# Deformable-convolution weights formed on chip for six of fourteen columns, with a new instruction order

## What was changed

The constant `expand` gets a third part that gives `px` without the column number of the partition. TensorE runs one more product for each sample (`px`), ScalarE copies it into column 0 of `c_w`, takes `|px - vx|` for the columns 5 down to 0, and forms the six hats in one `Relu`. Only the eight other columns are loaded from DRAM, for both samples by SyncE, and behind the load of the turned z. ScalarE issues no load of hats any more. ScalarE's first write to `c_w` waits until the third of seven pairs of d2 columns of the group before has been multiplied. All lists of steps (`PLAN`, `FROM`) are replaced: the number between groups goes from 60,897, with many single exceptions, to 56,819 throughout.

```diff
-    expand = np.zeros((128, 2, TAPS, HW), f)
+    expand = np.zeros((128, 3, TAPS, HW), f)
...
+            expand[at + 2, 2, k] = k % 3 - 1
...
-    "sync": {..., "f2": {5: 2, 6: 2}, "d2": {0: 2, 1: 1}, ...},
+    "sync": {..., "f2": {5: 2, 6: 2}, "d2": {1: 1, 2: 2}, ...},
...
-        def load_hats(eng, b, h, g):
-            if h == 0:
-                if g:
-                    filled(eng, "acc", g - 1, H)
+        def load_hats(sp, b, g):
+            if b == 0 and g:
+                filled(sp, "acc", g - 1, H)
...
-            lo, hi = VSPLIT[h].start * N, VSPLIT[h].stop * N
+            lo, hi = VSPLIT[1].start * N, VSPLIT[1].stop * N
...
 # TensorE, f2
+                if i == 4:
+                    tiles = [take(("px", b), g) for b in range(G)]
+                    wide = k128("expand").rearrange("p (x k) -> p x k", x=3)
+                    for b in range(G):
+                        mm(tiles[b][0:TV, 0:N], wide[half(b), 2, :], c_off[half(b), :])\
+                            .then_inc(R.filled(("px", b), g), 1)
 # TensorE, d2
+                    if part == 2:
+                        last.then_inc(c_free.sem, 1)
 # ScalarE, f2
                 if i == 4:
+                    if b == 0:
+                        if first(g):
+                            act.wait_ge(ranked, 1)
+                        else:
+                            act.wait_ge(c_free.sem, c_free.count(g - 1))
+                    filled(act, ("px", b), g)
+                    fn(c_w[b][:, 0, :], R.tile(("px", b), g)[0:TV, 0:N], ACT.Copy).then_inc(R.drained(("px", b), g), 1)
...
+                if i == 6:
+                    drained(act, ("px", b), g)
+                    near, along = c_w[b][:, VSPLIT[0], :], c_w[b][:, 0, :]
+                    for vx in reversed(range(VSPLIT[0].stop)):
+                        last = fn(c_w[b][:, vx, :], along, ACT.Abs, bias=-float(vx))
+                    last.then_inc(c_apart.sem, 1)
+                    act.wait_ge(c_apart.sem, c_apart.count(g, b + 1))
+                    fn(near, near, ACT.Relu, scale=-1.0, bias=1.0).then_inc(c_near.sem, 1)
 # ScalarE, d2
-                if i == 0:
-                    load_hats(act, 1, part, g)
 # VectorE, d2
-                    v.wait_ge(*hat_in[b][h].at(g))
+                    if h == 0:
+                        v.wait_ge(c_near.sem, c_near.count(g, b + 1))
+                    else:
+                        v.wait_ge(*hat_in[b].at(g))
 # SyncE, d2
-                if i == 0:
-                    load_hats(sp, 0, part, g)
-                else:
+                if i == 2:
+                    load_hats(sp, part, g)
+                if i == 1:
                     (load of the turned z)
```

More of the change, by code:

```diff
@@ L95, in shape_constants @@
             for k in range(TAPS):
-                expand[at + 2 * k, 0, k] = expand[at + 2 * k + 1, 1, k] = 1
+                expand[at + 2 * k, 0, k] = expand[at + 2 * k + 1, 1:, k] = 1
         at = b * MID + 2 * TAPS
         ground[at], ground[at + 1], ground[at + 2] = t // HW, t % HW, 1
-        expand[at, 0] = expand[at + 1, 1] = 1
+        expand[at, 0] = expand[at + 1, 1:] = 1
         for k in range(TAPS):
@@ L211 @@
 FROM = {
[L212 to L235, removed]
@@ L236 @@
-    "once": (84039,),
+    "n0": (0, 56819, 113638, 170457, 227276, 284095, 340914, 397733, 454552, 511371, 568190, 625009, 681828,
+        738647, 795466, 852285),
+    "c0": (0, 56819, 113638, 170457, 227276, 284095, 340914, 397733, 454552, 511371, 568190, 625009, 681828,
+        738647, 795466, 852285),
+    "n1": (0, 56819, 113638, 170457, 227276, 284095, 340914, 397733, 454552, 511371, 568190, 625009, 681828,
+        738647, 795466, 852285),
+    "s1": (0, 56819, 113638, 170457, 227276, 284095, 340914, 397733, 454552, 511371, 568190, 625009, 681828,
+        738647, 795466, 852285),
@@ new lines @@
+    "ta": (0, 56819, 113638, 170457, 227276, 284095, 340914, 397733, 454552, 511371, 568190, 625009, 681828,
+        738647, 795466, 852285),
+    "tb": (0, 56819, 113638, 170457, 227276, 284095, 340914, 397733, 454552, 511371, 568190, 625009, 681828,
+        738647, 795466, 852285),
+    "o1": (0, 56819, 113638, 170457, 227276, 284095, 340914, 397733, 454552, 511371, 568190, 625009, 681828,
+        738647, 795466, 852285),
+    "n2": (0, 56819, 113638, 170457, 227276, 284095, 340914, 397733, 454552, 511371, 568190, 625009, 681828,
+        738647, 795466, 852285),
@@ new lines @@
+    "f2": (0, 56819, 113638, 170457, 227276, 284095, 340914, 397733, 454552, 511371, 568190, 625009, 681828,
+        738647, 795466, 852285),
+    "d2": (0, 56819, 113638, 170457, 227276, 284095, 340914, 397733, 454552, 511371, 568190, 625009, 681828,
+        738647, 795466, 852285),
+    "n3": (0, 56819, 113638, 170457, 227276, 284095, 340914, 397733, 454552, 511371, 568190, 625009, 681828,
+        738647, 795466, 852285),
+    "k3": (0, 56819, 113638, 170457, 227276, 284095, 340914, 397733, 454552, 511371, 568190, 625009, 681828,
+        738647, 795466, 852285),
@@ L237 @@
+    "once": (0,),
 }
@@ L239 @@
     "tensor": (
[L240 to L249, removed]
@@ L250 @@
-        (297390,),
-        (300106, 300746, 302963),
-        (61968, 106689, 119060),
+        (18107,),
+        (61219, 62740, 65180, 68645, 75128, 75504, 81709, 86728, 92345, 116687),
+        (119560,),
+        (126758, 126758, 129434, 129434, 129434, 131211),
+        (137377, 141514, 143548, 144899),
+        (184866, 184866, 184866, 184866, 185904, 185904, 186112, 186306, 188088, 188088),
+        (194196, 195348, 201053, 201053),
+        (231056,),
+        (231678, 233199, 235086, 235086, 236551, 236846, 238391, 238603, 239651, 239651, 240033, 240033),
@@ L253 @@
+        (247651, 247651, 247651, 250217, 250217, 250217, 250217, 251016),
+        (256472,),
+        (287546, 288074, 297046),
+        (73905, 84093, 129177),
     ),
     "vector": (
[L255 to L268, removed]
+        (0, 18157),
+        (41123, 41141, 41268, 49519, 51759, 77912, 86619, 89984, 93220, 95807, 97253, 97636, 97826),
@@ new lines @@
+        (98110, 107434),
+        (108169, 118685, 126541, 126541),
+        (144326, 149546, 157046),
+        (157046, 164638, 167982, 167982, 169164, 170977, 172059, 176074, 176074, 178205, 178205, 178205, 178205,
+        178205, 178205, 178648, 178648, 182032),
+        (193285, 196485),
+        (206859, 211275, 211581),
+        (213978, 221343, 221442, 221808, 223995),
+        (237185, 237996, 238327, 239465, 250813, 251648),
+        (251648, 258275, 263044),
+        (296262, 306578),
@@ L269 @@
+        (11450, 33534, 35433, 54693, 84366, 95463, 108578, 113547, 113845, 121041, 137927, 143222, 143222, 145220),
     ),
@@ L271 @@
         (),
-        (58978, 99949, 99949, 106340, 107995, 110557, 111054, 111061, 111412),
+        (33450, 46453, 47763, 50449, 79178, 87037, 87108, 89112, 89499),
         (),
[L274 to L277, removed]
-        (),
-        (232855, 233787, 233787, 240369, 240369, 240369, 242214, 242214, 242460, 250581, 250581),
-        (264076, 264076, 292347, 292347, 292704),
-        (),
-        (295321, 304452, 304812, 340324, 352463, 352463),
-        (94516,),
+        (118374, 119221, 128408, 134156, 134156, 134168, 134168, 136925),
+        (143902, 145590),
+        (149218, 169742, 178707, 178707, 178707, 183927, 189536),
+        (201594, 202556),
+        (),
+        (203670, 203970, 204220, 209428, 209428, 209428, 219132, 219132, 223214, 227564, 229502, 238345, 239271),
+        (253259, 253259, 253259),
+        (),
+        (259391, 260104, 260104, 262671, 288698, 289625),
+        (115710,),
     ),
     "gpsimd": (
-        (102987,),
+        (12323,),
         (),
-        (183760,),
+        (117859,),
         (),
[L290 to L293, removed]
+        (128745, 133445, 134040, 145844),
+        (172618, 173901, 173901, 179952, 179952, 183525, 183645),
+        (184944, 185335, 187004, 188105),
+        (221602,),
         (),
         (),
-        (364618,),
+        (242646,),
         (),
-        (114468, 141637),
+        (76275, 124589),
     ),
     "sync": (
-        (545496,),
+        (176758,),
         (),
@@ L304 @@
         (),
-        (725433, 726423),
-        (745848, 745848),
-        (),
-        (),
-        (793133, 793133, 794662, 794662),
-        (795338, 799009, 801675),
-        (),
-        (966006,),
-        (545804, 576221),
+        (346562, 346562),
+        (400048, 400048),
+        (),
+        (),
+        (449009, 450811, 453564, 456508),
+        (456508, 456508, 456508),
+        (),
+        (557366,),
+        (177589, 177652),
     ),
@@ L583, in build @@
         hat_out = [landed(f"hat_out{b}") for b in range(G)]
-        hat_in = [[landed(f"hat_in{b}_{h}") for h in range(2)] for b in range(G)]
+        hat_in = [landed(f"hat_in{b}") for b in range(G)]
+        c_apart = sig("distances", G)
+        c_near = sig("hats_near", G)
+        c_free = sig("c_w_read")
```

(24 more changed lines are left out.)

## The computation

```python
offset = _conv3x3(out, off_w, off_b)
dy, dx = offset.reshape(B, 9, 2, H, W)[:, :, 0], ...[:, :, 1]
py = hh + ky + dy                 # ky, kx in -1, 0, 1
px = ww + kx + dx
val = v00*wy0*wx0 + v01*wy0*wx1 + v10*wy1*wx0 + v11*wy1*wx1   # bilinear, zero outside
out = einsum('bckhw,ock->bohw', val, w.reshape(Co, C, 9))
```

## Where the time went without the edit

| quantity | value |
|---|---|
| median of three runs | 1134.95 us (1133.67 to 1144.43) |
| profiled execution: time, span | 1137.99 us, 1135.9 us |
| TensorE (PE) busy | 949.5 us, 84% |
| VectorE (DVE) busy | 766.0 us, 67% |
| ScalarE (ACT) busy | 552.7 us, 49% |
| GpSimd (POOL) busy | 355.2 us, 31% |
| DMA bytes | 123.31 MB, mean 109 GB/s |
| granted TensorE clock | 0.87 of full speed |

### One profiled run, no edit

One profiled execution on the slowest core, in us unless ns is written; L12 is line 12 of the kernel. 1 busy time (PEld: TensorE's weight loads), 2 busy tenths in 40 slices (PEclk: granted clock), 3 DMA queues, 4 the chain that ended last, 5 costly groups with the idle time before them and its releaser, 6 DMA issues.

```text
span 1135.9 us, 19270 instructions
## 1 busy us (share of the span) xinstructions
PE 949.5 (84%) x7176; PEld 651.0 (57%) x7176; DVE 766.0 (67%) x2047; ACT 552.7 (49%) x1155; POOL 355.2 (31%) x320
## 2 busy tenths in 40 slices
PE   3779798998889898989889898989898998867534
PEld 2546476665656565756566665656575665545222
DVE  2658375868778795959596876968595958555232
ACT  1134353737365564647383736546464737261502
POOL 2012415243233414152433323250515233233100
PEclk9688769899999898989898996979898989886756
DMA  9011251424425161615243442516161524334160
GB/s 221 16 33 29 60 170 41 149 89 119 136 79 179 55 194 52 201 36 173 80 150 101 119 136 75 180 54 194 48 189 50 152 85 131 114 97 143 27 170 15
DMA packets 116546, 123.31 MB, mean 109 GB/s; under 512 B 64802, under 2 KB 99750, under 8 KB 116454
## 3 DMA queue, kind: packets, MB, share of 16 engines
q1 hardware_dynamic: 103492, 83.33, 26.0%
q10 hardware_dynamic: 6818, 25.04, 6.4%
q0 software_dynamic: 6144, 13.71, 4.0%
HBM read 84.32 MB, written 37.73 MB: 107 GB/s over the span
## 4 chain that ended last, share of the span: by engine, by line
PE 52%; DVE 15%; DMA 10%; issue 9%; ACT 6%; POOL 5%; SPq 1%; ACTq 1%; POOLq 0%; DVEq 0%
PE ps L620 49%; DMA y_turned<-b_yt 6%; POOL b_yp L1234 4%; DMA b_yp<-y_turned,b_to 4%; DVE x L1280 2%; ACT c_pad L955 2%; DVE y L1277 1%; PE ps L834 1%; DVE st L1307 1%; SPq L1795 1%; DVE b_adt L1272 1%; ACT y L955 1%; DVE b_yt L1283 1%; DVE y L1280 1%; PE ps L798 1%
## 5 line engine op out<-in xcount | busy, mean ns | idle before, releaser
L1234 POOL DMA_INDIRECT b_yp<-y_turned,b_to x64 | 82.5, 1289 | 311.0 <-DMA y_turned<-b_yt 296.4
L620 PE MATMUL ps<-y,inw 128*128 128x392 f32 x384 | 141.4, 506 | 0.2 <-DVE y L1277 0.2
L1186 POOL TENSOR_TENSOR rs<-ve,root 128x4 f32<-128x4 f32 x64 | 65.8, 1029 | 219.4 <-DVE ve L1276 219.0
L620 PE MATMUL ps<-c_w,c_zt 126*64 126x196 f32 x896 | 109.2, 400 | 21.5 <-DMA c_zt<-z_turned 18.0
L1307 DVE BATCH_NORM_STATS2 st<-x 128x6 f32<-128x196 f32 x256 | 73.5, 349 | 76.8 <-POOL x L1186 68.0
L620 PE MATMUL ps<-w,a_S 128*32 128x384 f32 (+2 forms) x1280 | 91.9, 431 | 26.2 <-DVE a_S L1280 24.1
L620 PEld LDWEIGHTS ps<-c_w,c_zt 126*64 126x64 f32 x896 | 73.7, 168 | 53.7 <-issue 36.4
L1272 DVE TENSOR_TENSOR c_w<-c_w,c_hat 126x1176 f32<-126x1176 f32 (+1 forms) x64 | 97.6, 1580 | 8.9 <-DMA c_w<-hat_turned 8.9
L955 ACT ACTIVATE x<-ps,cvec 128x392 f32<-128x392 f32 x32 | 18.7, 587 | 167.1 <-PE ps L620 167.1
L620 PEld LDWEIGHTS ps<-y,inw 128*128 128x128 f32 x384 | 69.3, 193 | 39.5 <-issue 3.0
L1208 POOL DMA_INDIRECT x_turned<-b_xt,b_to x64 | 63.6, 994 | 55.1 <-DVE b_xt L1283 43.1
(11 more groups left out here) (201 smaller groups left out, 2087.4 us busy)
## 6 DMA issues: line engine op xcount, KB each, us to landing
z_turned<-c_z SPq DMA_DIRECT2D x32, 441.0 KB
c_zt<-z_turned SPq DMA_DIRECT2D x16, 882.0 KB
c_w<-hat_turned ACTq DMA_DIRECT2D x16, 771.8 KB
c_w<-hat_turned SPq DMA_DIRECT2D x16, 771.8 KB
c_w<-hat_turned ACTq DMA_DIRECT2D x16, 578.8 KB
c_w<-hat_turned SPq DMA_DIRECT2D x16, 578.8 KB
b_xp<-x_turned SPq DMA_DIRECT2D x32, 222.0 KB
x<-in_x SPq DMA_DIRECT2D x32, 196.0 KB, 2.7
```

The source lines that it names most:

```text
L620: return nc.tensor.matmul(o, l, r, start=start, stop=stop)
L1186: return nc.gpsimd.tensor_tensor(out=o, in0=x, in1=y, op=op)
L1234: nc.gpsimd.indirect_dma_start(out=YP[:, m, h].rearrange("p b d -> p (b d)"), out_offset=None, in_=y_dram[g % 2], in_offset=bass.IndirectO ...
```

## Measured

The kernel now needs 3.6% less time.

The changed kernel takes 1098.06 us (median of four runs, 1095.03 to 1099.99), the kernel before 1137.99 us beside it, 39.9 us more. The ratio is 0.9642, with a 95% interval of 0.9585 to 0.9699. The profiled execution has a span of 1093.0 us against 1135.9 us, 42.9 us less.

What follows compares the result with a forecast made beforehand. TensorE was taken to bound the kernel; about 3.3 us of waits removed less 0.46 us of added products gives about 2.8 us a group, 15 x 2.8 = 42 us, so 1093 us, range 1062 to 1142 us.

Steps and rivals of the forecast that it cites:

- TensorE bounds the kernel, so only its idle time can be given back.: Middle of the run: TensorE busy 54.6 to 57.1 of about 61 us a group, leaving some 4 to 6 us to gain.
- steadier work keeps the clock near the upper level: TensorE in the new order: steadier work was taken to hold its granted clock near the upper level; no separate size given.
- A gain of 2.8 us a group: Middle groups: about 3.3 us of waits removed less 0.46 us of added products, 15 x 2.8 = 42 us over the run.
- The waits of the scan output, of the offset input and of the expert scales go.: TensorE waits, middle: 9.2, 5.5 and 4.7 us in four groups, 4.9 us a group; the new order removes about 3.3.
- Loading fewer hats pays little.: Hat loads into c_w: no such wait among TensorE's named waits, so loading fewer was said to pay little; no size given.
- z arrives early: Load of z, now ahead of fewer hats: its early arrival was a condition for the change to pay; no size given.
- The added work.: Per group: two TensorE products, 0.46 us; ScalarE operations of 7.6 and 3.5 us, some 11 us, bringing ScalarE to about 45.
- the slower case: ScalarE's 11 us precede evictions and scan steps; TensorE waits about 2 us more a group; 1165 us; slower by over 1%: 0.15.
- Start and end.: Start and end of the run: uniform numbers replace single exceptions; no change was counted.

## Afterwards

### Why the prediction was right, and which of its steps were wrong

The prediction said 1093 us, faster by about 42 us; the changed kernel takes 1098 us, at 0.9642 (0.9585 to 0.9699) of the time before. The total was right, its way there in good part not, and that they meet is in part luck. A group below is the work on two samples, and a record one of the two parts in which the profile shows a product.

**The main cause.** Two things together made the kernel faster, and neither did so alone in the places tried. First, the new order keeps TensorE's granted clock higher: between 180 and 890 us it rose from 0.92 to 0.96, and a group's products took 53.0 us in place of 56.0 us, although two were added. The products of the deformable convolution carry most of it. They used to follow a wait of 3 us for the gathered scan output and ran in part at half clock, 395 ns a record; now they run ahead of that wait, 331 ns a record, which is 1.8 us of a group. Second, six of the fourteen columns of interpolation weights (hats) no longer come from DRAM. With the new order and all columns loaded the kernel was not faster than before, at 1.0044 (1.0000 to 1.0088) with the hats behind the turned z and at 0.9994 (0.9961 to 1.0027) with them ahead of it. The clock was up in both (0.95 and 0.97), but TensorE stood idle for 97 and 99 us of 710, against 76 us in the changed kernel, and the wait that showed was for the hats (18.4 us) or for z (19.9 us), whichever stood behind the other. Hats between the stores and the load of z were not tried with the new order, so that fewer bytes are needed there is shown for two places only. With the hats on chip and the old order the kernel was slower, at 1.0376 (1.0290 to 1.0462).

**"TensorE bounds the kernel, so only its idle time can be given back."** The first half holds, the second failed. A group's idle time did not fall by 3.3 us, it rose from 5.7 to 6.4 us. What fell was the busy time, by 3.0 us. The prediction took it that steadier work keeps the clock near the upper level, but its sum has no term for that. A gain of 2.8 us a group was forecast and 2.3 us measured, 61.7 to 59.4 us, so a step that was wrong in kind came out near in size, by luck.

**"The waits of the scan output, of the offset input and of the expert scales go."** They did: in four groups 9.2, 5.5 and 4.7 us became 1.1, 2.2 and 0.2 us. But new ones took their room: 7.4 us for the expert mixture's padded input and 7.4 us ahead of a convolution of the last layer, where the view names no releaser but ScalarE's write of the input ends 0.05 us before the product starts. Between 180 and 890 us the two are 18.2 and 22.3 us, and the new order with all hats loaded has them too (16.3 and 22.3 us), so they come with the order. What counts is also what stands behind a wait. With the transposes of the scan output put four pairs of products earlier in the changed kernel, that wait rose from 9.1 to 33.9 us, the clock fell from 0.96 to 0.93, and a group took 4.6 us more, half of it idle time and half longer products. The reverse did not work in the old order: with the same step put later, that wait fell from 24.3 to 7.2 us, the clock stayed at 0.92, and the time was 0.9898 (0.9777 to 1.0020) of before. The deformable convolution's products did get faster there, 345 ns a record in place of 395, but those that make z took 517 ns in place of 448. So this wait can hold the clock down, but without it the slow time went to other products. Which waits would have to go in the old order stays open.

**"Loading fewer hats pays little."** This failed. It was read from the old order, in which no wait for hats showed; in the new order the loads were late in both places tried unless they were smaller. The condition that the prediction set beside it, that z arrives early, was the right lead. A transfer that is hidden in one order need not be so in the next.

**The added work.** ScalarE's addition was put at 11 us a group. In the middle it rose from 391.5 / 710 x 61.7 = 34.0 us to 490.9 / 710 x 59.4 = 41.1 us, by 7 us. The new operations took (39.3 + 28.4 + 8.1) / 12 = 6.3 us a group: the twelve that form distances 356 ns each and the two copies 337 ns, where up to 540 ns was assumed, and the two of 1176 columns 1184 ns, where 1761 ns was. ScalarE's loads of its function tables, 1283 ns each, were left out of the sum; they rose from 33 to 48 in that stretch, and the new order with all hats loaded has 44. TensorE's two added products were sized well: the expansions of the offsets rose from 12.7 to 18.4 us in twelve groups, 0.47 us a group against 0.46 us forecast. In the new order ScalarE's hats delayed little, as the waits for ScalarE are there without them too; in the old one they did what the slower case feared, with waits for ScalarE of 8.9 to 10.4 us in each of three places.

**Start and end.** No change was counted. From the first group's load of z to the last group's, fifteen groups on, the time was 929.9 us and is 886.7 us, 43.2 us less; ahead of the first it takes 2.2 us more and behind the last 1.9 us less. So nothing is gained outside the groups' distances, but the first and last distances, with fewer groups in flight, shrank by more than those of the middle, about 8 us in all beyond 15 x 2.3. The uniform numbers do not explain it: the kernel before with them took 0.9995 (0.9957 to 1.0033). Behind 890 us one wait for z fell from 18.0 to 10.1 us; whether it is a cause of the 8 us was not tested.

### What to carry to other kernels

When the busiest engine is TensorE, read its busy time as products at the granted clock, not as a fixed amount of work: see which group of products stands behind the longest waits, and put a long group ahead of such a wait rather than behind it. Then read the clock of the whole stretch, since the slow time can go to other products. Change the order and the bytes together, and judge neither by a trace of the old order alone: here each alone gained nothing, and both together 3.6%. If a load is late, try it in other places of its queue; if another transfer is then late each time, that speaks for too many bytes in that stretch.

### What the runs showed of the hardware beyond that

A wait costs TensorE more than its own length. With the gathered output's wait put back, a group grew by 2.4 us of idle time and by 2.2 us of longer products, at a clock of 0.93 in place of 0.96. Nor does the clock decide alone: the kernel with the highest clock in the middle (0.97, new order with all hats loaded ahead of z) was no faster than the one before.
